# Query bias moved into the matmul, and a reordered head and tail, in a fused group-norm and linear-attention block

## The chip, the cores and the metric

The kernel runs on one NeuronCore of one Trainium2 chip. The metric is the device time of one execution in microseconds, the median of several runs. Five engines work side by side, each through its own instructions in order: TensorE (PE in the profile; PEld is its weight load), VectorE (DVE), ScalarE (ACT), GpSimd (POOL) and SyncE (SP), which here only issues transfers. They wait for each other on semaphores.

## The reference

The input is x, 16 images of 64 channels and 16 x 16 pixels in fp32. What is computed, with the parts that matter here:

```python
x = x + block(_gn(x))                    # _gn: group norm without parameters, 32 groups of 2 channels

def block(x):
    res = x
    xn = group_norm(x, gn1_w, gn1_b, 32)
    q, k, v = split(einsum('oc,bchw->bohw', qkv_w, xn) + qkv_b)   # 128 rows each: 8 heads of 16
    q_norm = softmax(q * 16 ** -0.5, axis=pixels)
    k_norm = softmax(k, axis=channels of a head)
    context = einsum('bhdn,bhen->bhde', k_norm, v)
    out = einsum('bhde,bhdn->bhen', context, q_norm)
    out = einsum('oc,bchw->bohw', out_w, out) + out_b
    return group_norm(out, gn2_w, gn2_b, 1) + res
```

The softmax over pixels of q is unchanged by a constant added to a whole row of q, so the bias of q has no effect on q_norm. Both kernels rest on exact arithmetic like this only where they say so; the kernel before works with the maximum of q without its bias and adds and subtracts the bias again in the shift of the exponential.

## The kernel before

Two images form a pair p (0 to 7); their 2 x 64 channels fill the 128 partitions. Everything for a pair stays on the chip: one load (in four transfers: pair 0, pair 1, pairs 2 and 3, pairs 4 to 7), one store of 128 KB. There is no loop in the machine's sense. The order of every engine is written out by hand, in one function per step, called with p; each step begins with its semaphore waits, and an instruction that waits holds up all that stands behind it on its engine.

The steps of a pair, with the engine that does them:

- Statistics. For most pairs VectorE does `raw_stats(p)` and `channel_moments(p)` (lines 674 to 680); for the pairs in `SUMMED` ScalarE does a sum and a square per pair instead (`raw_sums`, `raw_squares`, lines 354 to 380). `group_average(g)` on TensorE and `group_variance(g)` on VectorE follow, for the groups of pairs 0; 1; 2 and 3; 4 to 7. GpSimd raises to the power -1/2 (`first_rstd`, `group_rstd`), and `affine(p)` writes the normalised input xn.
- Projections on TensorE: `keys(p)` and `values(p)` (pixels by channels; a bias by `add_bias`, one single-pass matmul per image with 64 rows, then fp32 matmuls) and `queries(p)` (channels by pixels, no bias matmul).
- Keys: `key_max` and `key_shift` on VectorE, `key_exp` on ScalarE, `key_sums` as a tree of additions on GpSimd (for the last pair `last_key_sums` on VectorE), `key_norm` and `scale_values` on VectorE, which multiplies the values instead of the keys.
- Queries: `query_max` and `query_shift` on VectorE, `query_exp` on ScalarE with the row sum beside it, `query_norm` (a reciprocal) on VectorE.
- `context(p)` on TensorE, `mask_context(p)` on VectorE keeps the blocks of the heads, `folds(p)` on TensorE multiplies them with the output weights, `fold_copy(p)` on ScalarE scales the result, `means(p)` and `outputs(p)` on TensorE.
- Second norm: `minus_mean` on VectorE, `squares` and `centred` on ScalarE, `variance` on TensorE, `variance_eps` on VectorE, `gn2_scale` on GpSimd, `output_scale` and `finish` on VectorE; SyncE stores.

PSUM is full: one bank each for keys and values of each image, two for the queries, and two, `o_ps[0]` and `o_ps[1]`, that the pairs use in turn for contexts, folds, outputs and (up to pair 4) the variance; the last pair uses a bank of the keys. `warm_up(n, to)` (line 476) is n single-pass matmuls of ones with 512 columns into a place that is written anew afterwards; `WARM` holds the counts of the four calls. They compute nothing that is used.

The order falls into a head (pairs 0 and 1, and what the later pairs need), a loop over i = 2 to 6 in which each engine works on pairs i+1 down to i-3, and a tail (from `folds(5)` on TensorE, `key_max(7)` on VectorE, `fold_copy(5)` on ScalarE). A turn of the loop on TensorE is: folds(i-2), queries(i), means and outputs(i-2), keys(i+1), context(i-1), values(i), variance(i-2).

Of the kernel before, what the change touches and what calls it, by code (L numbers as in the profile page):

```python
# [5 lines left out]
F32 = mybir.dt.float32  # L6
F32R = mybir.dt.float32r
# [21 lines left out]

GN1_W, GN1_B, OUT_B, GN2_W, GN2_B, LOW_ROW, Q_B, PARAMS = range(8)  # L30

# [10 lines left out]

SUMMED = ((2, 4), (5, 8))

WARM = (7, 5, 3, 6)


def attention_kernel(nc, x, params, weights, b_qkv, matrices, out):
    ctx = ExitStack()
    with ctx:  # L50
        def sb(name, shape, dt=F32):
            return ctx.enter_context(nc.sbuf_tensor(name, shape, dt))
# [18 lines left out]
        ones = sb("ones", [P, 128], F32R)  # L71
        xjunk = sb("xjunk", [P, 3, PIX])
        wjunk = sb("wjunk", [P, CHANNELS])
# [28 lines left out]
        nqmax = sb("nqmax", [HIDDEN, 2, 2])  # L102
        qshift = sb("qshift", [HIDDEN, 2, 2])
        q_bias = sb("q_bias", [HIDDEN, 1])
        eq = sb("eq", [HIDDEN, 3, 2, PIX])
# [28 lines left out]
        par_in, mats_in, w_in, b_in = (sem(n) for n in ("par_in", "mats_in", "w_in", "b_in"))  # L134
        half_ready, b_zero, ones_ready = sem("half_ready"), sem("b_zero"), sem("ones_ready")
        w_ready, bhigh_ready, b_ready = sem("w_ready"), sem("bhigh_ready"), sem("b_ready")
# [18 lines left out]
        ksum_ready, rks_ready, vs_ready = sem("ksum_ready"), sem("rks_ready"), sem("vs_ready")  # L155
        qmax_ready, qshift_ready, q_bias_ready = sem("qmax_ready"), sem("qshift_ready"), sem("q_bias_ready")
        qexp_ready, rq_ready = sem("qexp_ready"), sem("rq_ready")
        ctx_done, ctxm_ready, fold_done, fold_ready = (
# [63 lines left out]
        def _(pool):  # L222
            nc.gpsimd.memset(ones[:].bitcast(F32), 1.0).then_inc(ones_ready, 1)  # L223
            nc.gpsimd.memset(minus_half[:], -0.5).then_inc(half_ready, 1)

            def first_rstd(g):
# [70 lines left out]
            def residual(p):  # L297
                if not there(p):
# [5 lines left out]

            pool.wait_ge(par_in, DMA)
            nc.gpsimd.tensor_scalar(q_bias[:], par[:, Q_B:Q_B + 1], QSCALE, None,
                                    ALU.mult).then_inc(q_bias_ready, 1)
            pool.wait_ge(half_ready, 1)
# [27 lines left out]
        def _(act):  # L336
# [17 lines left out]
            def raw_sums(n):  # L354

                a, b = SUMMED[n]
                act.wait_ge(x_in[load_of(a)], DMA)
                for p in range(a, b):
                    nc.scalar.activation(xjunk[:, p % 3, :], x_sb[:, p, :], ACT.Copy,
                                         accum_out=xsum[:, 0, p:p + 1]).then_inc(xsum_ready, 1)  # L360
                act.wait_ge(xsum_ready, 3 * n + 2)
                nc.scalar.activation(xmv[:, a:b, 0], xsum[:, 0, a:b], ACT.Copy,
                                     scale=1.0 / PIX).then_inc(xmean_ready, 1)
# [8 lines left out]
            def raw_square(p):  # L372
                nc.scalar.activation(xjunk[:, p % 3, :], x_sb[:, p, :], ACT.Square, bias=xmv[:, p, 0:1],
                                     scale=-1.0, accum_out=xsum[:, 1, p:p + 1]).then_inc(xsq_ready, 1)

            def raw_variances(n):
                a, b = SUMMED[n]
                act.wait_ge(xsq_ready, 3 * n + 2)
                nc.scalar.activation(xmv[:, a:b, 1], xsum[:, 1, a:b], ACT.Copy,
                                     scale=1.0 / PIX).then_inc(xvar_ready, 1)  # L380
# [18 lines left out]
            def query_exp(p):  # L399
                if not there(p):  # L400
                    return
                r = p % 2
                act.wait_ge(qshift_ready, p + 1)
                wait(act, out_done, p - 2)
                wait(act, rq_ready, p - 2)
                for image in range(2):
                    last = nc.scalar.activation(eq[:, p % 3, image, :], q_ps[:, image, 0, :], ACT.Exp,  # L407
                                                bias=qshift[:, r, image:image + 1],
                                                accum_out=qs[:, p % 3, image:image + 1])
                last.then_inc(qexp_ready, 1)  # L410
# [44 lines left out]
            for i in range(2, PAIRS - 1):  # L455
                fold_copy(i - 2)
                key_exp(i)
                affine(i + 2)
                squares(i - 2)
                centred(i - 2)  # L460
                query_exp(i)
            fold_copy(PAIRS - 3)
            key_exp(PAIRS - 1)
            squares(PAIRS - 3)
            centred(PAIRS - 3)
            query_exp(PAIRS - 1)
            fold_copy(PAIRS - 2)
# [7 lines left out]
        def _(pe):  # L475
# [63 lines left out]
            def queries(p):  # L539
                if not there(p):  # L540
                    return
                r = p % 2
                wait(pe, qexp_ready, p)
                pe.wait_ge(w_ready, 1)
                for image in range(2):
                    nc.tensor.matmul(q_ps[:, image, 0, :], w_f[rows(image), Q], xn[rows(image), p % 3, :],  # L546
                                     start=True, stop=True, skip_group_check=True).then_inc(q_done[image], 1)

# [91 lines left out]
            context(0)  # L640
            group_average(3)
            keys(2)
            values(1)
            for i in range(2, PAIRS - 1):
# [8 lines left out]
            folds(PAIRS - 3)  # L653
            queries(PAIRS - 1)
            means(PAIRS - 3)
            outputs(PAIRS - 3)
            values(PAIRS - 1)
            context(PAIRS - 2)
            context(PAIRS - 1)
# [11 lines left out]
        def _(dve):  # L671
# [6 lines left out]
            def channel_moments(p):  # L678
                dve.wait_ge(xstat_ready, min(p, 2) + 1)
                nc.vector.bn_aggr(xmv[:, p, :], xstat[:, p, :]).then_inc(xmv_ready, 1)  # L680

# [80 lines left out]
            def query_max(p):  # L762
                if not there(p):
                    return
                for image in range(2):
                    dve.wait_ge(q_done[image], p + 1)
                wait(dve, qshift_ready, p - 1)
                nc.vector.tensor_reduce(nqmax[:, p % 2, :], q_ps[:, :, 0, :], AX.X, ALU.max,  # L768
                                        negate=True).then_inc(qmax_ready, 1)

            def query_shift(p):

                if not there(p):
                    return
                r = p % 2
                dve.wait_ge(qmax_ready, p + 1)
                wait(dve, q_bias_ready, 1)
                wait(dve, qexp_ready, p - 1)
                nc.vector.tensor_scalar(qshift[:, r, :], nqmax[:, r, :], q_bias[:], q_bias[:], ALU.subtract,  # L779
                                        ALU.add).then_inc(qshift_ready, 1)  # L780

# [96 lines left out]
            group_coefficients(1)  # L878
            affine(1)
            key_max(0)  # L880
            key_shift(0)
            query_max(0)
            query_shift(0)
            group_variance(2)
            key_max(1)
            key_shift(1)
            key_norm(0)
            scale_values(0)
            raw_stats(4)
# [36 lines left out]
            mask_context(PAIRS - 1)  # L926
            finish(PAIRS - 4)
            variance_eps(PAIRS - 3)
# [41 lines left out]
```

## Time and profile before

| | |
|---|---|
| time, median of 3 runs | 53.06 us (52.83 to 53.14) |
| time of the profiled execution | 52.83 us |
| its span | 50.9 us |
| granted clock of TensorE, mean | 0.989 |
| busy: PE, PEld | 42.7 us (84%), 30.7 us (60%) |
| busy: DVE, ACT, POOL | 41.2 us (81%), 34.2 us (67%), 29.2 us (57%) |
| moved by DMA | 2.66 MB |

The span is the time from the first to the last event of the profiled execution; its time as a run is 1.9 us more. A busy share is an average over the three stages. Two instructions of one engine may overlap by a little: the next one can start before the record of the one before ends. TensorE's records overlap much more, as its matmuls are pipelined, so for TensorE the distance from one start to the next says what a group costs, and not the length of the record.

### The profile page before, as it was taken

Reading aid. Unit: us, or ns where it says so; the run is one execution under the profiler, and the core shown is the slowest. Engines: PE = TensorE matmul, PEld = TensorE weight load, DVE = VectorE, ACT = ScalarE, POOL = GpSimd, SP = SyncE. Lnnn points to the kernel's source line nnn. Section 1 sums busy time; section 2 is a strip of 40 time slices with the busy share of each in tenths; the row PEclk is TensorE's granted clock in tenths of the full one; section 3 lists DMA queues with packets and bytes.
Section 4 is the critical chain, followed back from the end, with each engine's and each line's share of the span. In section 5 each row is a group of like instructions: output and inputs, shape, how many; then the busy total and the mean of one; then the engine's idle time right before and its main releaser. Section 6 shows DMA issues by size and latency. Waiting matters only on the chain. (4 is left out here: it accounts for less than half of the span.)

```text
span 50.9 us, 1569 instructions
## 1 busy us (share of the span) xinstructions
PE 42.7 (84%) x495; PEld 30.7 (60%) x495; DVE 41.2 (81%) x138; ACT 34.2 (67%) x115; POOL 29.2 (57%) x66
## 2 busy tenths in 40 slices
PE   2999959789999499999999999999999977795000
PEld 2769647646498339866875883986687556634000
DVE  2057999999999998989999999999999696643830
ACT  0184699999788098867958949876494475568300
POOL 3010670058996988899894874984783880032600
PEclk9999999999999999999999999999999999999995
DMA  0598950000000000000030030030020000031133
GB/s 0 136 208 284 363 201 0 0 0 0 0 0 19 0 0 0 6 0 0 5 111 0 0 109 0 0 103 13 0 71 32 6 0 0 0 110 47 62 103 103
DMA packets 2688, 2.66 MB, mean 52 GB/s; under 512 B 244, under 2 KB 2680, under 8 KB 2680
## 3 DMA queue, kind: packets, MB, share of 16 engines
q1 hardware_dynamic: 2528, 2.49, 15.7%
q10 hardware_dynamic: 152, 0.08, 0.6%
q8 instruction: 4, 0.07, 0.5%
q14 instruction: 4, 0.03, 0.2%
HBM read 1.52 MB, written 1.05 MB: 50 GB/s over the span
## 5 line engine op out<-in xcount | busy, mean ns | idle before, releaser
L275 POOL TENSOR_TENSOR tree<-ek 128x256 f32<-128x256 f32 x7 | 5.1, 724 | 5.7 <-ACT ek L397 5.7
L407 ACT ACTIVATE eq<-q_ps,qshift 128x256 f32<-128x256 f32 x16 | 7.4, 474 | 0.9 <-DVE qshift L779 0.9
L294 POOL TENSOR_TENSOR orstd<-ve,minus_half 128x1 f32<-128x1 f32 x8 | 4.4, 553 | 6.2 <-DVE ve L847 6.2
L420 ACT ACTIVATE fold<-o_ps,rq 128x65 f32<-128x65 f32 x14 | 3.6, 311 | 4.8 <-PE o_ps L582 4.8
L478 PE MATMUL q_ps<-ones 128*128 128x512 f32 x12 | 5.1, 579 | 1.0 <-POOL ones L223 1.0
L546 PE MATMUL q_ps<-xn,w_all 64*128 64x256 f32 x32 | 5.5, 421 | 0.3 <-ACT eq L407 0.3
L804 DVE TENSOR_TENSOR vs<-v_ps,rks 128x512 f32<-128x512 f32 x8 | 5.5, 689 | 0.2
L750 DVE TENSOR_REDUCE kmx<-k_ps 128x32 f32<-128x512 f32 x8 | 5.4, 675 | 0.2 <-PE k_ps L512 0.2
L759 DVE TENSOR_TENSOR ek<-k_ps,kmx 128x512 f32<-128x512 f32 x8 | 5.5, 682 | 0.1
L512 PE MATMUL k_ps<-w_all,xn 64*128 64x128 f32 x64 | 5.0, 274 | 0.5 <-DVE xn L724 0.5
L768 DVE TENSOR_REDUCE nqmax<-q_ps 128x2 f32<-128x512 f32 x8 | 5.4, 673 | 0.0
L431 ACT ACTIVATE osq<-o_ps,nb 128x256 f32<-128x256 f32 x7 | 3.3, 474 | 2.8 <-PE o_ps L605 2.0
L397 ACT ACTIVATE ek<-ek 128x512 f32<-128x512 f32 x8 | 5.0, 624 | 0.0
L568 PE MATMUL o_ps<-ek,vs 128*64 128x64 f32 x112 | 4.8, 228 | 0.1
L512 PE MATMUL v_ps<-w_all,xn 64*128 64x128 f32 x64 | 4.9, 271 | 0.0
L512 PEld LDWEIGHTS k_ps<-w_all,xn 64*128 64x128 f32 x64 | 4.3, 187 | 0.9 <-issue 0.9
L568 PEld LDWEIGHTS o_ps<-ek,vs 128*64 128x64 f32 x112 | 3.8, 137 | 1.3 <-DVE vs L804 0.6
L605 PE MATMUL o_ps<-eq,fold 128*64 128x256 f32 x28 | 4.4, 394 | 0.0
L302 POOL TENSOR_SCALAR skip<-x_sb,coef_p,rest 128x256 f32<-128x256 f32 x8 | 4.4, 554 | 0.0
L277 POOL TENSOR_TENSOR tree<-tree 128x128 f32<-128x128 f32 x7 | 4.0, 575 | 0.5
L478 PEld LDWEIGHTS q_ps<-ones 128*128 128x128 f32 x12 | 3.3, 295 | 1.6 <-POOL ones L223 1.0
L512 PEld LDWEIGHTS v_ps<-w_all,xn 64*128 64x128 f32 x64 | 4.3, 187 | 0.0
(96 smaller groups left out, 100.1 us busy)
## 6 DMA issues: line engine op xcount, KB each, us to landing
out_dram<-res SPq DMA_DIRECT2D x8, 128.0 KB, 1.7
x_sb<-x_dram SPq DMA_DIRECT2D x1, 512.0 KB, 4.9
x_sb<-x_dram SPq DMA_DIRECT2D x2, 128.0 KB, 2.4
x_sb<-x_dram SPq DMA_DIRECT2D x1, 256.0 KB, 4.0
w_all<-weights_dram SPq DMA_DIRECT2D x1, 224.0 KB, 3.8
mats<-matrices_dram SPq DMA_DIRECT2D x1, 160.0 KB, 4.8
par_avg<-params_dram ACTq DMA_DIRECT2D x1, 67.5 KB, 2.5
brow<-b_qkv_dram ACTq DMA_DIRECT2D x1, 6.0 KB
```

What stands on the lines that cost most here:

```text
L275: nc.gpsimd.tensor_tensor(tree[:], e[:, :, 0:8], e[:, :, 8:16], ALU.add).then_inc(tree_step, 1)
L294: nc.gpsimd.tensor_tensor(orstd[:, r:r + 1], ve[:, r:r + 1], minus_half[:, 0:1], ALU.pow).then_inc(gn2_ready, 1)
L397: nc.scalar.activation(ek[:, r, :], ek[:, r, :], ACT.Exp).then_inc(kexp_ready, 1)
L407: last = nc.scalar.activation(eq[:, p % 3, image, :], q_ps[:, image, 0, :], ACT.Exp, bias=qshift[:, r, image:image + 1], accum_out=qs[:, p ...
L478: nc.tensor.matmul(to, ones[:], ones[:].unsqueeze(1).broadcast_to([P, 4, 128]), start=True, stop=True, skip_group_check=True)
L512: ins = nc.tensor.matmul(to[:, image, 0, chunk, :], xn[rows(image), p % 3, chunk * 128:(chunk + 1) * 128], w_f[rows(image), part], start=( ...
L546: nc.tensor.matmul(q_ps[:, image, 0, :], w_f[rows(image), Q], xn[rows(image), p % 3, :], start=True, stop=True, skip_group_check=True).the ...
L568: ins = nc.tensor.matmul(context_of(p)[part, image, :], vs[:, r, cols], ek[:, r, cols], start=(image == 0 and chunk == 0), stop=(chunk == ...
L750: nc.vector.tensor_reduce(kmx[:].rearrange("p (i b) -> p i b", i=2), parts_of(k_ps), AX.X, ALU.max).then_inc(kmax_ready, 1)
L759: nc.vector.tensor_tensor(per_head(ek[:, r, :]), parts_of(k_ps), spread(kmx[:]), ALU.subtract).then_inc(ksub_ready, 1)
L768: nc.vector.tensor_reduce(nqmax[:, p % 2, :], q_ps[:, :, 0, :], AX.X, ALU.max, negate=True).then_inc(qmax_ready, 1)
L804: nc.vector.tensor_tensor(per_head(vs[:, r, :]), parts_of(v_ps), spread(rks[:]), ALU.mult).then_inc(vs_ready, 1)
```

## The change

The bias of q is now added in PSUM: `queries(p)` first multiplies the split bias (stationary) with a tile `scales` that is filled with 16 ** -0.5, and the fp32 matmuls add to it. `query_shift`, `q_bias` and their column of the parameters go; the exponential takes the negated maximum as it is. Pair 5 goes from ScalarE's statistics to VectorE's. On VectorE `raw_stats(4)` moves ahead of `key_max(0)`, `group_variance(2)` behind `key_shift(1)`. On TensorE `values(1)` comes before `keys(2)`. In the tail the order changes on all three engines, and two blocks of warm-up matmuls, of 2 and 4, come in. ScalarE's scratch output goes to `osq` and `oc` instead of `xjunk`.

```diff
-GN1_W, GN1_B, OUT_B, GN2_W, GN2_B, LOW_ROW, Q_B, PARAMS = range(8)
+GN1_W, GN1_B, OUT_B, GN2_W, GN2_B, LOW_ROW, PARAMS = range(7)
...
-SUMMED = ((2, 4), (5, 8))
+SUMMED = ((2, 4), (6, 8))
 
-WARM = (7, 5, 3, 6)
+WARM = (7, 5, 3, 6, 2, 4)
...
+            nc.gpsimd.memset(scales[:].bitcast(F32), QSCALE).then_inc(scales_ready, 1)
...
-            pool.wait_ge(par_in, DMA)
-            nc.gpsimd.tensor_scalar(q_bias[:], par[:, Q_B:Q_B + 1], QSCALE, None,
-                                    ALU.mult).then_inc(q_bias_ready, 1)
...
# ScalarE, query_exp(p)
-                act.wait_ge(qshift_ready, p + 1)
+                act.wait_ge(qmax_ready, p + 1)
...
-                                                bias=qshift[:, r, image:image + 1],
+                                                bias=nqmax[:, r, image:image + 1],
...
# ScalarE, the tail
+            key_exp(PAIRS - 1)
             fold_copy(PAIRS - 3)
-            key_exp(PAIRS - 1)
+            query_exp(PAIRS - 1)
             squares(PAIRS - 3)
             centred(PAIRS - 3)
-            query_exp(PAIRS - 1)
             fold_copy(PAIRS - 2)
...
# TensorE, queries(p)
                 wait(pe, qexp_ready, p)
+                pe.wait_ge(b_ready, 1)
                 pe.wait_ge(w_ready, 1)
+                pe.wait_ge(scales_ready, 1)
+                for image in range(2):
+                    nc.tensor.matmul(q_ps[:, image, 0, :], bsplit[rows(image), Q], scales[rows(image), 0:PIX],
+                                     start=True, stop=False, skip_group_check=True)
                 for image in range(2):
                     nc.tensor.matmul(q_ps[:, image, 0, :], w_f[rows(image), Q], xn[rows(image), p % 3, :],
-                                     start=True, stop=True, skip_group_check=True).then_inc(q_done[image], 1)
+                                     start=False, stop=True, skip_group_check=True).then_inc(q_done[image], 1)
...
# TensorE, the head and the tail
             group_average(3)
+            values(1)
             keys(2)
-            values(1)
...
             folds(PAIRS - 3)
             queries(PAIRS - 1)
+            pe.wait_ge(ve_ready, PAIRS - 3)
+            warm_up(WARM[4], o_of(PAIRS - 2))
+            context(PAIRS - 2)
+            values(PAIRS - 1)
             means(PAIRS - 3)
             outputs(PAIRS - 3)
-            values(PAIRS - 1)
-            context(PAIRS - 2)
+            warm_up(WARM[5], k_ps[:, 1, :, :, :].rearrange("p u c d -> p (u c) d"))
             context(PAIRS - 1)
             folds(PAIRS - 2)
             variance(PAIRS - 3)
...
# VectorE, query_max(p)
-                wait(dve, qshift_ready, p - 1)
+                wait(dve, qexp_ready, p - 1)
...
-            def query_shift(p):
...
-                nc.vector.tensor_scalar(qshift[:, r, :], nqmax[:, r, :], q_bias[:], q_bias[:], ALU.subtract,
-                                        ALU.add).then_inc(qshift_ready, 1)
...
# VectorE, the head
             affine(1)
+            raw_stats(4)
             key_max(0)
             key_shift(0)
             query_max(0)
-            query_shift(0)
-            group_variance(2)
             key_max(1)
             key_shift(1)
+            group_variance(2)
             key_norm(0)
             scale_values(0)
-            raw_stats(4)
+            raw_stats(5)
             channel_moments(4)
+            channel_moments(5)
             query_max(1)
-            query_shift(1)
             group_variance(3)
...
# VectorE, the loop and the tail
                 minus_mean(i - 2)
-                query_shift(i)
                 finish(i - 3)
                 query_norm(i - 1)
 
             key_max(PAIRS - 1)
             mask_context(PAIRS - 3)
+            variance_eps(PAIRS - 4)
             key_shift(PAIRS - 1)
             key_norm(PAIRS - 2)
             scale_values(PAIRS - 2)
+            query_max(PAIRS - 1)
             query_norm(PAIRS - 2)
-            variance_eps(PAIRS - 4)
             last_key_sums()
+            key_norm(PAIRS - 1)
             minus_mean(PAIRS - 3)
-            key_norm(PAIRS - 1)
-            query_max(PAIRS - 1)
             scale_values(PAIRS - 1)
-            query_shift(PAIRS - 1)
-            output_scale(PAIRS - 4)
             mask_context(PAIRS - 2)
             query_norm(PAIRS - 1)
             mask_context(PAIRS - 1)
+            output_scale(PAIRS - 4)
             finish(PAIRS - 4)
```

## Rows read from the trace of the kernel before

**Rows 1.** Busy time and granted clock, 17.3 to 38.5 us: length, PE, PEld, DVE, ACT, POOL, PEclk, DMA

```profile
17.30:38.50 21.20, 21.12 (x290) 15.24 (x290) 20.33 (x59) 16.40 (x54) 16.95 (x37) 1.00 0.08 27
```

**Rows 2.** TensorE's timeline, one turn: start us, us, line, operation, out<-in, shapes, count

```profile
30.04 0.45 PE L582 MATMUL o_ps<-w_all,ctxm 64*64 64x65 f32 x8
30.42 0.70 PE L546 MATMUL q_ps<-xn,w_all 64*128 64x256 f32 x4
31.13 0.28 PE L593 MATMUL o_ps<-fold,qs 128*64 128x1 f32 x4
...
32.59 0.69 PE L568 MATMUL o_ps<-ek,vs 128*64 128x64 f32 x16
33.20 0.39 PE L502 MATMUL v_ps<-bsplit,ones 64*128 64x256 f32 x2
...
33.96 0.38 PE L620 MATMUL o_ps<-ssq,mats 128*128 128x1 f32 x2
34.28 0.45 PE L582 MATMUL o_ps<-w_all,ctxm 64*64 64x65 f32 x8
```

**Rows 3.** The same view, queries of pairs 0 and 1

```profile
8.30 0.61 PE L546 MATMUL q_ps<-xn,w_all 64*128 64x256 f32 x4
...
11.57 0.70 PE L546 MATMUL q_ps<-xn,w_all 64*128 64x256 f32 x4 [0.25 <-ACT eq L407]
```

**Rows 4.** The same view, six warm-up matmuls, and the last of them alone

```profile
12.20 1.66 PE L478 MATMUL o_ps<-ones 128*128 128x512 f32 x6
...
13.46 0.40 PE L478 MATMUL o_ps<-ones 128*128 128x512 f32 x1
```

**Rows 5.** ScalarE's timeline, the fold copy of the same turn

```profile
30.56 0.52 ACT L420 ACTIVATE fold<-o_ps,rq 128x65 f32<-128x65 f32 x2 [0.72 <-PE o_ps L582]
```

**Rows 6.** TensorE's timeline, the head

```profile
9.59 0.38 PE L502 MATMUL k_ps<-bsplit,ones 64*128 64x256 f32 x2 [0.36 <-DVE ek L759]
9.81 0.61 PE L512 MATMUL k_ps<-w_all,xn 64*128 64x128 f32 x8
...
15.13 0.39 PE L502 MATMUL k_ps<-bsplit,ones 64*128 64x256 f32 x2
...
15.71 0.36 PE L502 MATMUL v_ps<-bsplit,ones 64*128 64x256 f32 x2
...
17.31 0.45 PE L582 MATMUL o_ps<-w_all,ctxm 64*64 64x65 f32 x8 [0.78 <-DVE ctxm L823]
```

**Rows 7.** TensorE's timeline, folds of pair 5 and of pair 7

```profile
38.53 0.45 PE L582 MATMUL o_ps<-w_all,ctxm 64*64 64x65 f32 x8
...
44.04 0.45 PE L582 MATMUL k_ps<-w_all,ctxm 64*64 64x65 f32 x8
```

**Rows 8.** VectorE's timeline, the head

```profile
10.37 0.15 DVE L688 TENSOR_TENSOR dev<-xmv,o_ps 128x2 f32<-128x2 f32 x1
...
10.94 0.48 DVE L704 TENSOR_SCALAR pow_in<-gvar 128x2 f32<-128x2 f32 x1
...
11.53 0.68 DVE L750 TENSOR_REDUCE kmx<-k_ps 128x32 f32<-128x512 f32 x1
...
13.23 0.69 DVE L804 TENSOR_TENSOR vs<-v_ps,rks 128x512 f32<-128x512 f32 x1
13.84 0.42 DVE L676 BATCH_NORM_STATS2 xstat<-x_sb 128x6 f32<-128x256 f32 x1
...
16.39 0.67 DVE L750 TENSOR_REDUCE kmx<-k_ps 128x32 f32<-128x512 f32 x1
```

**Rows 9.** VectorE's timeline, end of the loop and tail

```profile
34.38 0.16 DVE L847 TENSOR_SCALAR ve<-o_ps 128x1 f32<-128x1 f32 x1
...
37.84 0.68 DVE L759 TENSOR_TENSOR ek<-k_ps,kmx 128x512 f32<-128x512 f32 x1
...
38.81 0.69 DVE L804 TENSOR_TENSOR vs<-v_ps,rks 128x512 f32<-128x512 f32 x1
...
43.61 0.17 DVE L813 RECIPROCAL rq<-qs 128x2 f32<-128x2 f32 x1 [0.77 <-ACT eq L407]
```

More of the change, by code:

```diff
@@ L71, in attention_kernel @@
         ones = sb("ones", [P, 128], F32R)
-        xjunk = sb("xjunk", [P, 3, PIX])
+        scales = sb("scales", [P, PIX], F32R)
         wjunk = sb("wjunk", [P, CHANNELS])
@@ L102, in attention_kernel @@
         nqmax = sb("nqmax", [HIDDEN, 2, 2])
-        qshift = sb("qshift", [HIDDEN, 2, 2])
-        q_bias = sb("q_bias", [HIDDEN, 1])
         eq = sb("eq", [HIDDEN, 3, 2, PIX])
@@ L134, in attention_kernel @@
         par_in, mats_in, w_in, b_in = (sem(n) for n in ("par_in", "mats_in", "w_in", "b_in"))
-        half_ready, b_zero, ones_ready = sem("half_ready"), sem("b_zero"), sem("ones_ready")
+        half_ready, b_zero, ones_ready, scales_ready = sem("half_ready"), sem("b_zero"), sem("ones_ready"), sem("scales_ready")
         w_ready, bhigh_ready, b_ready = sem("w_ready"), sem("bhigh_ready"), sem("b_ready")
@@ L155, in attention_kernel @@
         ksum_ready, rks_ready, vs_ready = sem("ksum_ready"), sem("rks_ready"), sem("vs_ready")
-        qmax_ready, qshift_ready, q_bias_ready = sem("qmax_ready"), sem("qshift_ready"), sem("q_bias_ready")
-        qexp_ready, rq_ready = sem("qexp_ready"), sem("rq_ready")
+        qmax_ready, qexp_ready, rq_ready = sem("qmax_ready"), sem("qexp_ready"), sem("rq_ready")
         ctx_done, ctxm_ready, fold_done, fold_ready = (
@@ L358, in raw_sums @@
                 for p in range(a, b):
-                    nc.scalar.activation(xjunk[:, p % 3, :], x_sb[:, p, :], ACT.Copy,
+                    nc.scalar.activation(osq[:, p % 2, :], x_sb[:, p, :], ACT.Copy,
                                          accum_out=xsum[:, 0, p:p + 1]).then_inc(xsum_ready, 1)
-                act.wait_ge(xsum_ready, 3 * n + 2)
+                act.wait_ge(xsum_ready, 2 * n + 2)
                 nc.scalar.activation(xmv[:, a:b, 0], xsum[:, 0, a:b], ACT.Copy,
@@ L372, in raw_square @@
             def raw_square(p):
-                nc.scalar.activation(xjunk[:, p % 3, :], x_sb[:, p, :], ACT.Square, bias=xmv[:, p, 0:1],
+                nc.scalar.activation(oc[:, p % 2, :], x_sb[:, p, :], ACT.Square, bias=xmv[:, p, 0:1],
                                      scale=-1.0, accum_out=xsum[:, 1, p:p + 1]).then_inc(xsq_ready, 1)
@@ L377, in raw_variances @@
                 a, b = SUMMED[n]
-                act.wait_ge(xsq_ready, 3 * n + 2)
+                act.wait_ge(xsq_ready, 2 * n + 2)
                 nc.scalar.activation(xmv[:, a:b, 1], xsum[:, 1, a:b], ACT.Copy,
@@ L678, in channel_moments @@
             def channel_moments(p):
-                dve.wait_ge(xstat_ready, min(p, 2) + 1)
-                nc.vector.bn_aggr(xmv[:, p, :], xstat[:, p, :]).then_inc(xmv_ready, 1)
+                dve.wait_ge(xstat_ready, p + 1 if p < 2 else p - 1)
+                ins = nc.vector.bn_aggr(xmv[:, p, :], xstat[:, p, :])
+                if p != 4:
+                    ins.then_inc(xmv_ready, 1)
             def group_variance(g):
@@ L766, in query_max @@
                     dve.wait_ge(q_done[image], p + 1)
-                wait(dve, qshift_ready, p - 1)
+                wait(dve, qexp_ready, p - 1)
                 nc.vector.tensor_reduce(nqmax[:, p % 2, :], q_ps[:, :, 0, :], AX.X, ALU.max,
                                         negate=True).then_inc(qmax_ready, 1)
-            def query_shift(p):
[L773 to L778, printed above, removed]
-                nc.vector.tensor_scalar(qshift[:, r, :], nqmax[:, r, :], q_bias[:], q_bias[:], ALU.subtract,
-                                        ALU.add).then_inc(qshift_ready, 1)
             def key_norm(p):
@@ L949 @@
     low_row = np.where(c % 64 < 32, 0.0, -1.0).astype(np.float32)
-    params = np.stack([np.concatenate([arr["L0_conv_" + n]] * 2) for n in names] + [low_row, arr["L0_conv_qkv_b"][:HIDDEN]], axis=1)
+    params = np.stack([np.concatenate([arr["L0_conv_" + n]] * 2) for n in names] + [low_row], axis=1)
     group = (c[:, None] // GROUP_CH == c[None, :] // GROUP_CH) / GROUP_CH
```

## The prediction

> **What bounds the kernel now.** I read the page for the shares of the engines, then the busy time by stage, then the timelines of TensorE, VectorE and ScalarE. From the first head-masked fold at 17.3 us to the last one of the loop at 38.5 us, TensorE is busy for 21.12 of 21.20 us at a granted clock of 1.00, and VectorE for 20.33 [rows 1]. Which of the two leads is seen in one turn of the loop [rows 2]: TensorE goes folds, queries, means and outputs with keys, context, values, variance, folds, and the next turn begins 34.28 - 30.04 = 4.24 us later. I find one opening in it. The queries of pair 1, which nobody holds up at their end, occupy TensorE for 12.20 - 11.57 = 0.63 us [rows 3, 4], those in the loop for 31.13 - 30.42 = 0.71 [rows 2]: the means after them wait for the fold copy on ScalarE, which ends at 30.56 + 0.52 = 31.08 [rows 5]. So 0.08 us a turn are free there, nothing elsewhere. VectorE has gaps in its turn and follows. Whatever delays the first folds therefore delays the end in full, and whatever is added to a turn beyond those 0.08 us is paid five times.
>
> There are three stages: the head up to folds(0) at 17.31 [rows 6], where VectorE's order decides; the loop, where TensorE does; and the tail from folds(5) at 38.53 to folds(7) at 44.04 [rows 7], where both alternate. From folds(7) on the work is the same in both kernels, so its shift is the shift of the end.
>
> **Head.** VectorE loses two query shifts, gets one more pair's statistics (pair 5 leaves ScalarE), and does those of pair 4 ahead of key_max(0). The statistics took 0.42 us [rows 8]; the next instruction of this engine starts some 0.08 us before its predecessor ends, so key_shift(0) is 0.34 late. Keys(1) on TensorE wait for it: 9.59 becomes 9.93. They are done 9.81 + 0.61 - 9.59 = 0.83 us after their start [rows 6], at 10.76, and with about 0.1 us for the wait on two semaphores key_max(1) starts at 10.86. Before, group_variance(2) filled this gap; now it stands behind key_shift(1), and VectorE idles about 0.45 us. From key_max(1) to scale_values(0) were 13.23 - 11.53 = 1.70 us [rows 8]; group_variance(2) now lies between. It occupied 11.53 - 10.37 = 1.16 us, but one instruction in it, at 10.94, lasted 0.48 where its neighbour of the same size at 10.37 took 0.15, so I take 0.84. scale_values(0) comes at 10.86 + 1.70 + 0.84 = 13.40, 0.17 late.
>
> That 0.48 is where GpSimd was in the first addition of its key-sum tree. The Trainium skill, "SBUF — State Buffer", says of its shared port pair (table of terms) that VectorE and GpSimd arbitrate for it and the loser blocks for the whole instruction; by that rule the late place is free, as GpSimd then waits for just this result. Without it the head would be 0.32 us worse; the row bears it out for the old place.
>
> Context(0) follows those values, and with it all of TensorE: the matmuls at 15.13 start at 15.30. There the order is swapped. Values(1) now take 15.71 - 15.13 = 0.58 us [rows 6] first, so keys(2) start at 15.88, are done 0.83 later and seen at 16.81. VectorE, which reached key_max(2) at 16.39 without a pause [rows 8], now waits for them: 0.42 late. mask_context(0) and folds(0) follow it. I take +0.43 us (folds(0) at 17.74). The ends: +0.17 if only the late values count, +0.75 if the long instruction stays long. What ScalarE saves (one sum, one square) and what GpSimd saves (q_bias) lies in front of waits; the memset of `scales` is made 7 us before its first reader. They are nothing, in either direction.
>
> **Loop.** Query_shift goes (VectorE, not the bound: nothing), and the bias enters as one single-pass pair of matmuls with 64 rows and 256 columns per turn. The same shape in the key bias occupies 9.81 - 9.59 = 0.22 us [rows 6]. It comes ahead of queries of the same tiling, which then needn't expose their first weight load: queries behind such matmuls were busy for 0.61 us instead of 0.70 [rows 3]. The slot becomes 0.63 + 0.22 - 0.09 = 0.76 against 0.71, +0.05 a turn, for turns 2 to 6 +0.25 us. The ends are 0 (it all fits beside the fold copy) and 5 x (0.85 - 0.71) = 0.70 if nothing overlaps. The waits added on `b_ready` and `scales_ready` are long satisfied.
>
> **Tail, on TensorE.** Durations from [rows 2]: folds 0.38; means with outputs 32.59 - 31.13 less 0.76 for keys = 0.70; context 0.61; keys or values 0.76; variance 0.32. The warm-up matmuls: six of them start over 13.46 - 12.20 = 1.26 us [rows 4], 0.25 apart, and the last holds up the next group for about as long as a 256-column group does plus its drain, 0.32. Two cost 0.57, four 1.08. The new order from folds(5) is folds 0.38, queries with bias 0.76, two warm-ups 0.57, context(6) 0.61, values(7) 0.76, means and outputs(5) 0.70, four warm-ups 1.08, context(7) 0.61, folds(6) 0.38, variance(5) 0.32, folds(7): 6.17 us of uninterrupted TensorE, where 44.04 - 38.53 = 5.51 have passed before [rows 7]. Without its warm-ups the list is 4.52, so the old tail held about 1.1 us of idling, and 1.65 us of warm-ups are put in.
>
> Changing the tiling costs time here: the loop's weight loads start only after the matmuls before them have drained. The Trainium skill, "TensorEngine Tiling (Array Packing)", Key Properties, has the rule that a change of tiling mode, not of the tile alone, drains TensorE. Both blocks of warm-ups stand between groups of another tiling; by that rule each brings a drain (my 0.32), without it they cost 0.50 and 1.00 and the tail is 0.15 us shorter.
>
> **Tail, on VectorE.** variance_eps(4) moves ahead of key_shift(7). ve of pair 3 came at 34.38, 0.42 us after the variance matmuls at 33.96 [rows 2, 9]; those of pair 4 lie 0.32 before folds(5), so VectorE can't pass this wait before 0.10 us after folds(5), while it had key_shift(7) at 37.84, 0.69 before folds(5) [rows 7, 9]. Behind it queue key_shift(7), key_norm(6), scale_values(6). With 0.08 for ve and 38.81 - 37.84 = 0.97 from key_shift to scale_values [rows 9], whose result takes 0.69 more, context(6) can start 0.05 later, 1.89 us after folds(5); TensorE comes to it after 1.71. This wait adds 0.18. The next, scale_values(7), stands behind minus_mean(5), which needs outputs(5): its values are there about 5.1 us after folds(5), when TensorE comes to context(7) at 5.20; no wait, but no slack. key_exp(7) ahead of fold_copy(5) delays that copy to some 2.0 us after folds(5), long before means(5) at 3.3. query_exp(7) now ends around 3.5, before variance(5) needs its bank at 6.0, and query_norm(7) no longer holds up mask_context(7), which stands right behind it: it came at 43.61 after 0.77 us of waiting for the exponential [rows 9]. That is the gain of the new order, and TensorE's longer list swallows it. Tail: 6.17 + 0.18 - 5.51 = +0.84 us; ends +0.5 (warm-ups without drain, wait covered) and +1.2 (values(7) late as well).
>
> **Sum.** 0.43 + 0.25 + 0.84 = +1.52 us. The profiled execution took 52.83 us with a span of 50.9; its run is the lowest of three, the median is 53.06. On its own time the sum gives 54.35, on the median 54.6; I predict 54.4.
>
> **Rivals.** (1) *The exponential leaves the chain*, faster. mask_context(7) could follow context(7) at once; with TensorE's list not filled up, it would come about 0.6 us earlier, at 52.2 to 52.4 us. It decides where the warm-ups and the late vs fit into the 1.1 us of idling; for it speaks that wait of 0.77 us, against it 1.65 us of warm-ups. Chance 8%. (2) *Head and tail cancel*: the query shifts taken off VectorE pull the head ahead by as much as the tail loses, no change at 53.0. That needs key_max(1) and key_max(2) without waits; 6%. (3) *Only the tail costs*: the head's waits are covered and the bias fits beside the fold copy: +0.84, 53.7 to 53.9; for it, VectorE's work in the head does shrink. 14%. (4) *The bias is paid in full* in each turn, and the values of pair 7 are late: +2.0 to 2.3, 54.9 to 55.1; 12%. My forecast has 60%. The range 53.6 to 55.0 takes in the forecast with its bounds, (3) and most of (4). A difference of 0.5% is about what a measurement of this kernel tells from none; faster is (1), the same is (2), slower the rest: 8%, 6%, 86%.
>
> **What would show it.** Right: VectorE idle by 0.4 us or more before key_max(1) and again before key_max(2); folds(0) at about 17.7; turns of 4.29 us with TensorE without gaps; ve of pair 4 ahead of an idle VectorE of some 0.8 us and key_shift(7) after folds(5); 6.3 us between folds(5) and folds(7). Wrong: folds(0) at or before 17.3, turns of 4.24 or of 4.38, context(7) starting on a wait that the four warm-ups merely fill, or folds(7) less than 5.5 us after folds(5). What would overturn the sign is warm-ups that cost nothing because vs of pair 7 is later than they are in both kernels.

## The result, and the profile after

The changed kernel is slower: 54.72 us (median of 4 runs, 54.72 to 55.77) against 52.95 of the kernel before in the same runs, a ratio of 1.033 (95% interval 1.028 to 1.038), forecast 54.4. Here and below a ratio leaves out runs that lie over 1.5% above the fastest of their kernel, as the one at 55.77 us does, while the times are medians of all runs unless the text says otherwise. Its profiled execution took 54.70 us with a span of 52.9, against 52.83 and 50.9.

First the busy time in the loop, the line that answers to [rows 1] (stretch, its length, PE, PEld, DVE, ACT, POOL, granted clock, DMA share, GB/s):

```profile
17.80:39.10 21.30, 21.28 (x300) 15.74 (x300) 19.38 (x52) 16.34 (x54) 16.19 (x37) 1.00 0.09 28
```

TensorE is again without gaps (21.28 of 21.30 us) at the full clock, and VectorE now does 19.38 us of work where it had 20.33. The work taken off VectorE is real, and it was taken off an engine that does not set the pace here. TensorE's timeline of the changed kernel answers to [rows 2, 6, 7]:

```profile
17.82 0.45 PE L582 MATMUL o_ps<-w_all,ctxm 64*64 64x65 f32 x8 [1.07 <-DVE ctxm L817]
...
30.64 0.45 PE L582 MATMUL o_ps<-w_all,ctxm 64*64 64x65 f32 x8
31.02 0.39 PE L543 MATMUL q_ps<-scales,bsplit 64*128 64x256 f32 x2
...
31.77 0.28 PE L593 MATMUL o_ps<-fold,qs 128*64 128x1 f32 x4
...
34.91 0.45 PE L582 MATMUL o_ps<-w_all,ctxm 64*64 64x65 f32 x8
...
39.18 0.45 PE L582 MATMUL o_ps<-w_all,ctxm 64*64 64x65 f32 x8
...
40.31 0.73 PE L473 MATMUL o_ps<-ones 128*128 128x512 f32 x2
41.10 0.69 PE L568 MATMUL o_ps<-ek,vs 128*64 128x64 f32 x16
...
43.17 1.19 PE L473 MATMUL k_ps<-ones 128*128 128x512 f32 x4
44.67 0.69 PE L568 MATMUL k_ps<-ek,vs 128*64 128x64 f32 x16 [0.30 <-DVE vs L798]
...
45.98 0.45 PE L582 MATMUL k_ps<-w_all,ctxm 64*64 64x65 f32 x8
```

Three distances say where the time went. Folds(0) start at 17.82 instead of 17.31: +0.51 us in the head. A turn takes 34.91 - 30.64 = 4.27 us instead of 4.24, and folds(5) come at 39.18 instead of 38.53: +0.14 more in five turns. From folds(5) to folds(7) pass 45.98 - 39.18 = 6.80 us instead of 5.51: +1.29 in the tail. That is 1.94 us of the 2.0 by which the span grew.

VectorE's timeline of the changed kernel, in the head and in the tail, answers to [rows 8, 9]:

```profile
10.88 0.69 DVE L755 TENSOR_REDUCE kmx<-k_ps 128x32 f32<-128x512 f32 x1 [0.42 <-PE k_ps L507]
...
13.46 0.69 DVE L798 TENSOR_TENSOR vs<-v_ps,rks 128x512 f32<-128x512 f32 x1
...
16.88 0.69 DVE L755 TENSOR_REDUCE kmx<-k_ps 128x32 f32<-128x512 f32 x1 [0.33 <-PE k_ps L507]
...
39.29 0.16 DVE L841 TENSOR_SCALAR ve<-o_ps 128x1 f32<-128x1 f32 x1 [0.70 <-PE o_ps L620]
39.37 0.69 DVE L764 TENSOR_TENSOR ek<-k_ps,kmx 128x512 f32<-128x512 f32 x1
...
43.34 0.16 DVE L832 TENSOR_TENSOR nb<-obc,o_ps 128x1 f32<-128x1 f32 x1 [0.66 <-PE o_ps L605]
43.92 0.69 DVE L798 TENSOR_TENSOR vs<-v_ps,rks 128x512 f32<-128x512 f32 x1 [0.42 <-issue]
```

VectorE now idles 0.42 us ahead of key_max(1) and 0.33 ahead of key_max(2), each time for TensorE's keys. In the tail it stands 0.70 us in front of ve of pair 4, with key_shift(7) behind it at 39.37; and minus_mean(5) at 43.34 waits 0.66 us for outputs(5), with scale_values(7) behind it. Between minus_mean(5) and scale_values(7) lie another 0.42 us for which no semaphore is late; the view puts them down to "issue".

### The profile page after: what moved, and what is told of

Read it like the earlier page. It is cut to its first block, busy times and chain, and to the rows that moved or that the text cites. A ratio compares the mean times of both kernels' runs of the same rounds, so it can differ in the third digit from the quotient of the medians.

```text
span 52.9 us, 1603 instructions
## 1 busy us (share of the span) xinstructions
PE 44.8 (85%) x517; PEld 32.6 (62%) x517; DVE 40.7 (77%) x132; ACT 33.3 (63%) x111; POOL 28.6 (54%) x66
## 3 DMA queue, kind: packets, MB, share of 16 engines
HBM read 1.52 MB, written 1.05 MB: 48 GB/s over the span
## 4 chain that ended last, share of the span: by engine, by line
PE 62%; DVE 22%; issue 9%; ACT 1%; POOL 0%; DVEq 0%; ACTq 0%; POOLq 0%
PE o_ps L568 8%; PE q_ps L473 6%; PE k_ps L507 6%; PE v_ps L507 6%; PE o_ps L605 6%; PE o_ps L582 4%; PE v_ps L497 4%; PE q_ps L546 4%; DVE vs L798 4%; PE k_ps L497 4%; PE q_ps L543 3%; PE o_ps L620 3%; DVE kmx L755 3%; DVE res L859 2%; PE o_ps L593 2%
## 5 line engine op out<-in xcount | busy, mean ns | idle before, releaser
L402 ACT ACTIVATE eq<-q_ps,nqmax 128x256 f32<-128x256 f32 x16 | 7.4, 472 | 0.5 <-DVE nqmax L773 0.5
L546 PE MATMUL q_ps<-xn,w_all 64*128 64x256 f32 x32 | 4.8, 375 | 0.0
L227 POOL TENSOR_TENSOR rstd<-pow_in,minus_half 128x1 f32<-128x1 f32 (+1 forms) x3 | 1.8, 606 | 4.8 <-DVE pow_in L709 4.7
L384 ACT ACTIVATE xn<-x_sb,coef_b,coef_a 128x256 f32<-128x256 f32 x6 | 3.5, 595 | 1.4 <-POOL coef_b L253 1.4
```

## The experiments

Ratios are to the kernel before, run beside each.

**No warm-ups in the tail.** The forecast had given the tail's loss to TensorE's longer list, 1.65 us of it warm-ups. The two blocks are taken out:

```diff
-WARM = (7, 5, 3, 6, 2, 4)
+WARM = (7, 5, 3, 6, 0, 0)
```

> The changed kernel with both tail blocks of warm-up matmuls at count 0. Theory W (waits): context(6) starts when vs of pair 6 is there (41.10 us), context(7) when vs of pair 7 is there (44.67), and the warm-ups only fill the time before; nothing moves, 54.7 us within 0.1, folds(5) to folds(7) stays at 6.8 us. Theory L (TensorE's list, the forecast's): the warm-ups stand on the path; paid in full they give back 1.65 us (53.1), by the forecast's own gates 0.1 to 0.3 us.

Measured: 54.77 and 54.94 us in the two runs that the ratio takes, 1.035 (1.030 to 1.041), against 1.033 with the warm-ups. Its two other runs took 56.03 and 56.47 us at a mean granted clock of 0.93, where no other run here has less than 0.95; no profile of them shows why. TensorE's timeline of this kernel, folds(5), both contexts and folds(7):

```profile
39.19 0.45 PE L582 MATMUL o_ps<-w_all,ctxm 64*64 64x65 f32 x8
...
41.15 0.69 PE L568 MATMUL o_ps<-ek,vs 128*64 128x64 f32 x16 [0.77 <-issue]
...
44.73 0.69 PE L568 MATMUL k_ps<-ek,vs 128*64 128x64 f32 x16 [1.43 <-DVE vs L798]
...
46.04 0.45 PE L582 MATMUL k_ps<-w_all,ctxm 64*64 64x65 f32 x8
```

All four stand within 0.06 us of where they stood. Taken out alone, the warm-ups give nothing back: context(7) starts when VectorE has the values ready, with or without matmuls ahead of it.

**minus_mean(5) behind scale_values(7).** The other cover of the same gap:

```diff
             key_norm(PAIRS - 1)
-            minus_mean(PAIRS - 3)
             scale_values(PAIRS - 1)
+            minus_mean(PAIRS - 3)
```

> The changed kernel with minus_mean(5) behind scale_values(7) on VectorE, warm-ups kept. Theory W: scale_values(7) no longer waits for outputs(5) and comes 0.38 us after key_norm(7), at 42.7 instead of 43.9; context(7) then starts when the four warm-ups are out, at 44.25 instead of 44.67; about -0.4 us, 54.3. Theory L, or a pause of VectorE's sequencer that belongs to scale_values itself: context(7) stays near 44.67, 54.7.

Measured: 54.37 us, ratio 1.026 (1.023 to 1.030). TensorE's timeline of this kernel:

```profile
39.19 0.45 PE L582 MATMUL o_ps<-w_all,ctxm 64*64 64x65 f32 x8
...
43.18 1.19 PE L473 MATMUL k_ps<-ones 128*128 128x512 f32 x4
44.30 0.69 PE L568 MATMUL k_ps<-ek,vs 128*64 128x64 f32 x16
...
45.61 0.45 PE L582 MATMUL k_ps<-w_all,ctxm 64*64 64x65 f32 x8
```

Context(7) starts at 44.30 with no wait beside it, 44.30 - 43.18 = 1.12 us after the first of the four warm-ups: now these are what it stands behind. The gain is the 0.37 us that they leave. The edit also took the pause of 0.42 us away: scale_values(7) starts at 42.80, 0.46 us after key_norm(7), with no idle time noted. So this run alone does not part the wait from the pause.

**Both.** 

> Both edits together: no tail warm-ups, and minus_mean(5) behind scale_values(7). Theory W: with both covers gone context(7) starts at 43.45 behind vs of pair 7; folds(7) at 44.8 instead of 46.0, -1.2 us, 53.5, though neither edit alone gives more than 0.4. Theory L: the gains of the two single edits add up, and no more.

Measured: 53.72 us, ratio 1.014 (1.011 to 1.017). VectorE's and TensorE's timelines of this kernel:

```profile
42.30 0.35 DVE L781 RECIPROCAL rks<-ks 128x32 f32<-128x32 f32 x1
42.81 0.69 DVE L798 TENSOR_TENSOR vs<-v_ps,rks 128x512 f32<-128x512 f32 x1 [0.15 <-DVE rks L781]
```

```profile
39.16 0.45 PE L582 MATMUL o_ps<-w_all,ctxm 64*64 64x65 f32 x8
...
43.56 0.69 PE L568 MATMUL k_ps<-ek,vs 128*64 128x64 f32 x16 [0.29 <-DVE vs L798]
...
44.86 0.45 PE L582 MATMUL k_ps<-w_all,ctxm 64*64 64x65 f32 x8
```

Context(7) starts at 43.56, folds(7) at 44.86. From folds(5) to folds(7) pass 5.70 us against 6.80 with neither edit, 6.85 and 6.42 with one: the two together give 1.10 us where their single gains add up to 0.33. Two covers of one gap lay over each other. Of the 1.10 us about 0.4 are the pause, and the rest is the wait for outputs(5). The expected -1.2 us came out as -1.0.

**Eight empty instructions.** For the 0.42 us for which nothing is late, VectorE gets eight memsets of one column in its first wait.

> The changed kernel with eight memsets of one element each ahead of VectorE's first wait, where it idles for 1.9 us. They do no work on the path, but move all later instructions of this engine. If the 0.42 us pause in front of scale_values(7), for which no semaphore is late, is the engine's instruction stream being refilled, it goes from this place or moves to another; time 54.3 to 54.8. If it belongs to the waits of scale_values(7), it stays at 0.42 us and the time at 54.7.

Measured: 54.37 us (2 runs), ratio 1.026 (1.022 to 1.031). VectorE's timeline of this kernel:

```profile
15.01 0.69 DVE L776 TENSOR_REDUCE nqmax<-q_ps 128x2 f32<-128x512 f32 x1 [0.31 <-issue]
...
43.36 0.16 DVE L835 TENSOR_TENSOR nb<-obc,o_ps 128x1 f32<-128x1 f32 x1 [0.66 <-PE o_ps L606]
43.56 0.69 DVE L801 TENSOR_TENSOR vs<-v_ps,rks 128x512 f32<-128x512 f32 x1
```

minus_mean(5) waits for outputs(5) as before and stands at 43.36, but scale_values(7) follows 0.20 us later instead of 0.58, and the kernel is 0.35 us faster for work added. No more than that can come of it: context(7) now starts at 44.31, 1.13 us after the first of its four warm-ups, as with minus_mean(5) moved (44.30). A gap with nothing late stands in front of query_max(1) instead, 0.31 us at 15.01, where the changed kernel has none and VectorE had time to spare. So the pause belongs to a place in VectorE's instruction stream and not to its waits. That it is a refill of that stream fits, but no run shows the refill itself.

**variance_eps(4) behind scale_values(6).** The wait that holds up key_shift(7), alone:

```diff
             mask_context(PAIRS - 3)
-            variance_eps(PAIRS - 4)
             key_shift(PAIRS - 1)
             key_norm(PAIRS - 2)
             scale_values(PAIRS - 2)
+            variance_eps(PAIRS - 4)
```

> The changed kernel with variance_eps(4) behind scale_values(6) instead of ahead of key_shift(7). Theory W: the idle 0.7 us ahead of ve go, vs of pair 6 is there 0.8 us earlier, but context(6) then stands behind the first two warm-ups and starts at about 40.95 instead of 41.10; alone it gives 0.1 to 0.2 us, 54.5 to 54.6 (plus or minus the pause of 0.42 us, if it moves). Rival: the misplaced wait is the tail's cost by itself, -0.7 us, 54.0.

Measured: 54.66 us, ratio 1.033 (1.029 to 1.038). VectorE's and TensorE's timelines of this kernel:

```profile
38.60 0.68 DVE L764 TENSOR_TENSOR ek<-k_ps,kmx 128x512 f32<-128x512 f32 x1
...
39.57 0.69 DVE L798 TENSOR_TENSOR vs<-v_ps,rks 128x512 f32<-128x512 f32 x1
```

```profile
39.28 0.45 PE L582 MATMUL o_ps<-w_all,ctxm 64*64 64x65 f32 x8
...
40.41 0.73 PE L473 MATMUL o_ps<-ones 128*128 128x512 f32 x2
41.07 0.69 PE L568 MATMUL o_ps<-ek,vs 128*64 128x64 f32 x16
```

key_shift(7) is 0.77 us earlier, the values for context(6) are ready at 40.26, and context(6) starts at 41.07 all the same, 0.66 us after the first of the two warm-ups. That is 1.79 us after folds(5) instead of 1.92, and folds(7) come 6.67 us after folds(5) instead of 6.80; folds(5) themselves were 0.10 us later in this profile, so little is left in the time. This is the first pair of covers: the misplaced wait and the first block of warm-ups hide each other, as the second wait and the second block do. No run takes out this pair alone; in the run with all repairs context(6) starts 1.19 us after folds(5).

**Keys ahead of values in the head.** 

```diff
             group_average(3)
-            values(1)
             keys(2)
+            values(1)
```

> The changed kernel with keys(2) ahead of values(1) again, as before; nothing else. The forecast's step: VectorE stands 0.33 us before key_max(2) only because values(1) go first on TensorE; that idle time goes, folds(0) comes at 17.5 us instead of 17.82, time 54.4. Rival: the late folds(0) come from VectorE's own order, and the swap is free: 54.7.

Measured: 54.35 us, ratio 1.026 (1.024 to 1.028). VectorE's timeline of this kernel, and TensorE's first folds:

```profile
16.61 0.67 DVE L755 TENSOR_REDUCE kmx<-k_ps 128x32 f32<-128x512 f32 x1
```

```profile
17.53 0.45 PE L582 MATMUL o_ps<-w_all,ctxm 64*64 64x65 f32 x8 [0.65 <-DVE ctxm L817]
```

key_max(2) follows without a wait and folds(0) start at 17.53, 0.29 us earlier. This profile hides a part of the gain: raw_stats(4), which the change put ahead of key_max(0), began at 8.27 us instead of 8.12, because the last load of x took 5.6 us to land and not 5.0. In the next run it begins at 8.13, and folds(0) at 17.41, so the swap is worth about 0.4 us. The forecast had 0.26 for it (0.43 - 0.17).

**All four repairs.** 

> The changed kernel with four edits: keys(2) ahead of values(1), no tail warm-ups, variance_eps(4) behind scale_values(6), minus_mean(5) behind scale_values(7). Theory W: the three covers of the tail are all gone, context(6) starts right behind queries(7), folds(5) to folds(7) about 5.0 us instead of 6.8, and folds(0) at 17.5: 52.7 to 52.9 us, no slower than the kernel before. If much more than 53.1 is measured, a cost of the change is not among those found.

Measured: 52.69 us (10 runs), ratio 0.9965 (0.994 to 0.999). TensorE's timeline of this kernel:

```profile
17.41 0.45 PE L582 MATMUL o_ps<-w_all,ctxm 64*64 64x65 f32 x8 [0.66 <-DVE ctxm L817]
...
38.77 0.45 PE L582 MATMUL o_ps<-w_all,ctxm 64*64 64x65 f32 x8
...
39.96 0.69 PE L568 MATMUL o_ps<-ek,vs 128*64 128x64 f32 x16
...
42.61 0.69 PE L568 MATMUL k_ps<-ek,vs 128*64 128x64 f32 x16 [0.51 <-DVE vs L798]
...
43.92 0.45 PE L582 MATMUL k_ps<-w_all,ctxm 64*64 64x65 f32 x8
```

Folds(0) at 17.41, folds(5) at 38.77, folds(7) 5.15 us later. Four edits that move three steps and drop six matmuls give back the whole loss, 2.0 us, though alone one of them gave nothing, one 0.06, one 0.35 and one 0.37. The pause in front of scale_values(7) is gone here too, and is a part of it.

**The parts of the change on the kernel before.** The head alone:

> The kernel before with the head of the change alone: pair 5 to VectorE's statistics, raw_stats(4) ahead of key_max(0), group_variance(2) behind key_shift(1), values(1) ahead of keys(2); query_shift stays. The step of the forecast: VectorE waits before key_max(2) for keys(2), folds(0) at 17.7 to 17.9 us instead of 17.31, turns of 4.24 us, time +0.5 us (53.5). Rival: the head costs nothing by itself, and the late folds(0) come from the bias matmuls: +0.0 to 0.1.

Measured: 53.66 us, ratio 1.013 (1.006 to 1.019), folds(0) at 17.99 and turns of 4.24 us in its profile. In this profile the loads came later: raw_stats(4) begins at 8.30 us, in the profile after at 8.12, and key_max(0) at 8.65 instead of 8.46. Without these 0.19 us folds(0) would lie at 17.8, where the forecast's step has them. The idle time that was expected ahead of key_max(2) isn't there: with query_shift kept, VectorE reaches it at 17.05, as keys(2) become ready.

The bias of q alone:

> The kernel before with the bias of q as a matmul and without query_shift, nothing else changed. The step of the forecast: turns of 4.27 us instead of 4.24, +0.16 us over five turns; in the head and the tail the missing query_shift gives back some 0.3 us each on VectorE's path, so 52.5 to 52.9 us, no slower than before. Rival: the bias is paid in full in each turn (0.14 us or more a turn), 53.7.

Measured: ratio 0.998 (0.993 to 1.004), but this rests on four of ten runs. They lie on two levels, 52.6 to 52.8 with one at 53.3, and six at 53.6 to 53.7; the median of all ten is 53.60, against 52.98 for the kernel before. Whether the bias alone costs time is therefore open; its profile (53.27 us) shows the parts. The turns are 4.27 us: from its folds(1) to folds(4), 22.27 to 35.10, which excludes the bias paid in full. The tail gives back 0.35 us as expected, 39.38 to 44.54 from folds(5) to folds(7), 5.16 instead of 5.51. The gain expected in the head did not come (folds(0) at 18.00):

```profile
6.11 0.31 ACT L348 ACTIVATE w_all<-w_all 128x128 f32<-128x128 f32 x1 [1.45 <-DMA w_all<-weights_dram]
```

```profile
13.30 0.35 DVE L792 RECIPROCAL rks<-ks 128x32 f32<-128x32 f32 x1 [0.99 <-POOL ks L288]
```

The weights arrived at 6.11 us in this execution, and all of ScalarE's head is later by that; key_norm(0) waits 0.99 us for the key sums. Before, query_shift(0) and the long instruction of [rows 8] filled this time. A VectorE that is ahead only waits longer. That the late folds(0) are the load's is seen beside the better kernel below, whose VectorE has the same head: there the weights came at 5.67, 0.44 us earlier, key_norm(0) 0.39 us earlier and folds(0) 0.47.

The tail alone:

> The kernel before with the tail of the change alone, query_shift(7) right behind query_max(7). Theory W: folds(5) stays at 38.5 us, folds(7) comes 6.7 to 6.9 us later instead of 5.51; +1.2 us, 54.2. The forecast's +0.84 would be 53.8.

Measured: 54.27 us over four runs, ratio 1.017 (1.009 to 1.024) from the two at 53.59 and 54.01. In its profile folds(5) to folds(7) take 6.43 us (39.70 to 46.13), without a pause ahead of scale_values(7): +0.92 us, and not the expected +1.2 or more. What is missing is about the pause, and +0.92 is near the +0.84 that the forecast had for the tail. The profiled execution took 54.87 us, and folds(0) came at 18.49 in it, though the edit touches nothing ahead of them. values(0) on TensorE, in this profile and then in that of the kernel before:

```profile
8.52 1.06 PE L512 MATMUL v_ps<-w_all,xn 64*128 64x128 f32 x8
```

```profile
7.74 0.62 PE L512 MATMUL v_ps<-w_all,xn 64*128 64x128 f32 x8
```

The same eight matmuls start 0.78 us later and take 1.06 us instead of 0.62, though the granted clock reads 1.00 in both profiles there. So this execution's late folds(0) belong to TensorE's pace in the head, and the tail can be read beside them.

**A better kernel.** No bias of q at all, no query_shift, TensorE's order as before, and from the new tail only this:

```diff
# VectorE
             variance_eps(PAIRS - 4)
+            query_max(PAIRS - 1)
             last_key_sums()
             minus_mean(PAIRS - 3)
             key_norm(PAIRS - 1)
-            query_max(PAIRS - 1)
             scale_values(PAIRS - 1)
# ScalarE
             key_exp(PAIRS - 1)
+            query_exp(PAIRS - 1)
             squares(PAIRS - 3)
             centred(PAIRS - 3)
-            query_exp(PAIRS - 1)
```

> The kernel before without query_shift and without any bias of q (a softmax over pixels cancels it), and with one idea of the change's tail done alone: query_max(7) goes into the idle time ahead of last_key_sums, query_exp(7) ahead of squares(5), while TensorE's order stays. Expected: no bias, no shift: folds(0) 0.3 to 0.5 us earlier, turns of 4.24 us; mask_context(7) no longer waits for the exponential, folds(5) to folds(7) 4.9 us instead of 5.5; together 51.9 to 52.2 us. Rival: the head's gain is lost at the first wait of TensorE, and the tail is bound by folds and fold copies: 52.7 or more.

Measured: 52.44 us (9 runs), ratio 0.991 (0.988 to 0.994), faster than both. TensorE's and VectorE's timelines of this kernel:

```profile
17.53 0.45 PE L579 MATMUL o_ps<-w_all,ctxm 64*64 64x65 f32 x8 [0.94 <-DVE ctxm L820]
...
38.73 0.45 PE L579 MATMUL o_ps<-w_all,ctxm 64*64 64x65 f32 x8
...
43.70 0.45 PE L579 MATMUL k_ps<-w_all,ctxm 64*64 64x65 f32 x8
```

```profile
39.95 0.69 DVE L765 TENSOR_REDUCE nqmax<-q_ps 128x2 f32<-128x512 f32 x1
...
43.16 0.29 DVE L820 TENSOR_TENSOR ctxm<-k_ps,mats 128x128 f32<-128x128 f32 x1 [0.42 <-PE k_ps L565]
```

query_max(7) fills the idle time behind ve, mask_context(7) follows context(7) at 43.16 instead of 43.70, and folds(5) to folds(7) take 4.97 us. In the head nothing is gained (17.53), as the rival said and as in the bias run: key_norm(0) waits 0.60 us for the key sums. The weights came 0.25 us later than in the profile before, which is about what folds(0) are late by (0.22).

> The kernel before without query_shift and bias of q, with query_max(7) and query_exp(7) early (as the last run but one of this kind, 52.4), and pair 5 moved from ScalarE's statistics to VectorE's, both raw_stats(4) and raw_stats(5) in the 0.6 us in which VectorE waits for the key sums ahead of key_norm(0). Expected: key_exp(0) on ScalarE no longer late, folds(0) at 17.2 to 17.4 us instead of 17.53, 52.1 us. Rival: TensorE's group average is the head's bound, nothing gained, 52.4.

Measured: 52.94 us (12 runs), ratio 0.998 (0.996 to 1.000), a step back of 0.5 us. VectorE's and GpSimd's timelines of this kernel:

```profile
10.50 0.74 DVE L703 TENSOR_SCALAR pow_in<-gvar 128x2 f32<-128x2 f32 x1
...
13.34 0.33 DVE L786 RECIPROCAL rks<-ks 128x32 f32<-128x32 f32 x1
...
42.11 0.69 DVE L803 TENSOR_TENSOR vs<-v_ps,rks 128x512 f32<-128x512 f32 x1 [0.36 <-PE o_ps L565]
```

```profile
10.48 0.73 POOL L275 TENSOR_TENSOR tree<-ek 128x256 f32<-128x256 f32 x1 [3.31 <-ACT ek L394]
```

key_exp(0) is earlier, and with it GpSimd's first addition: the instruction on 2 elements that began beside it took 0.74 us and ended when the addition did. The two statistics that should have filled a gap then pushed key_norm(0) to 13.34, where it had been at 12.91 in the run before. That makes the expected gain of the head a loss, but a small one: folds(0) at 17.64 instead of 17.53.

Most of the step back is in the tail, which the edit doesn't touch: folds(5) to folds(7) take 5.29 us (38.87 to 44.16) instead of 4.97. scale_values(7) starts 0.71 us after key_norm(7), in the run before 0.39, after 0.36 us idle. The view names context(6), but the program doesn't wait for it there, and in the run before scale_values(7) started at 41.65, in the middle of context(6) (41.29 to 41.98). Nothing that it waits for is late, so this looks like the pause again, brought to this place by two more instructions in VectorE's stream. That it is the same pause was not tested.

## Why the prediction was right or wrong

**The head: right in mechanism, the parts mis-sized.** +0.43 forecast, +0.51 measured. key_shift(0) is late by the statistics, VectorE idles before key_max(1) (0.45 forecast, 0.42 measured, at 10.88, two hundredths from the forecast place), scale_values(0) come at 13.46 (forecast 13.40) and key_max(2) at 16.88 (16.81). The idle time before key_max(2) is 0.33 us, where the forecast wanted 0.4 or more. Without the swap folds(0) come at 17.41, so the statistics and group_variance(2) cost 0.10 us (0.17 forecast) and the swap about 0.4 (0.26). The instruction of 0.48 us did become short: 0.17 us at its new place. There the Trainium skill, "SBUF — State Buffer" (Terms, shared port pair), was followed. The trace agrees: at the old place the instruction ended at 11.42, GpSimd's addition at 11.39, and in the last run above it took 0.74 us beside GpSimd's 0.73.

**The loop: right in mechanism, a little too large.** The slot of the queries with their bias is 31.77 - 31.02 = 0.75 us (0.76 forecast, 0.71 before). Five turns gave +0.14 instead of +0.25, as a turn grew by 0.03 and not 0.05.

**The tail: the sign right, the size and half of the cause wrong.** +0.84 forecast, +1.29 measured. The durations were good: 39.18 to 41.10 is 1.92 us (1.89), two warm-ups cost 0.66 (0.57), four 1.12 (1.08). The Trainium skill, "TensorEngine Tiling (Array Packing)", Key Properties, has a drain at such changes of tiling. Both costs lie above the 0.50 and 1.00 us that the forecast had without a drain, so the trace agrees, though no run puts the same matmuls between groups of one tiling.

The step that failed is the one on the second wait: "its values are there about 5.1 us after folds(5), when TensorE comes to context(7) at 5.20; no wait, but no slack". The values were there at 44.61, 5.43 us after folds(5), and context(7) at 5.49. About 0.36 us of that is the pause in VectorE's instruction stream (44.61 against 44.25 with the eight memsets), which no row of before could place; without it the 5.1 would have held. The 5.20 doesn't come out of the forecast's own list, which gives 4.86 + 0.18 = 5.04; TensorE was done with the warm-ups at 43.17 + 1.12 = 44.29, or 5.11. So the list took 0.12 us more than forecast, the first wait 0.05 less, and the second, put at nothing, took 0.38.

With this the sentence that TensorE's longer list swallows the gain is only half true: taken out, the list's warm-ups give nothing back. Two chains of nearly one length set the tail. One is TensorE's list. The other goes across the engines: variance(4), ve(4), key_shift(7), vs(6), context(6), values(7), outputs(5), nb(5), vs(7), context(7), and the warm-ups lie in its gaps and just short of them. I had worked out both lengths, 1.71 against 1.89 and 5.20 against 5.1, and then put the loss on the list because the sum was made along it.

**The sum.** The time came 0.3 us above the forecast, in range, and part of that closeness is luck. The span grew by 2.0 us where +1.52 was forecast. The loop was 0.11 us too large against 0.08 too small in the head, and the median of the kernel before lies 0.12 above its profiled execution, which brings the difference of the times down to 1.77.

**The rivals.** (1) would have needed what the repairs do: with the warm-ups gone, both waits moved and the swap undone, the early exponential pays, and 52.7 us are measured. (2) and (3) needed VectorE without waits in the head, and it waits 0.42 and 0.33 us. (4), the bias paid in full, is excluded by the turns of 4.27; the late values of pair 7 in it are what came.

## What to carry to other kernels

When two items cover the same gap, a wait and some filler, taking out either shows nothing, and the gain appears only with both: test them together before calling one free. In an engine that runs in order, ask of each instruction moved forward what it waits for, not how long it takes; 0.16 us of variance_eps held up a chain by 0.8. A step moved ahead also brings its own wait along: raw_stats(4) in front of key_max(0) made the head wait for the last load of x where that came late. And take a step off an engine only where that engine ends the wait: in the loop VectorE lost a microsecond of work here, and the kernel gained nothing.

## What the runs showed of the hardware that was not expected

VectorE can pause for about 0.42 us between two instructions with nothing late on any semaphore. It did so in front of scale_values(7) in all four profiles in which as many VectorE instructions stand ahead of it as in the changed kernel (0.42, 0.43, 0.42 and 0.43 us). Eight empty instructions ahead take it from this place, a gap of 0.31 us appears in front of query_max(1), and the kernel is 0.35 us faster. A comparison of two orders that differ by a few instructions can be off by that much; the tail alone was, and the last run above seems to have been.

The head depends on when the loads arrive, and each head on another load. ScalarE took up the weights between 5.23 and 6.26 us in the profiles here. In the changed kernel that cost nothing up to 5.84 (folds(0) at 17.83 with 5.23, at 17.80 with 5.84); there the last load of x counts, and where it landed after 5.6 us and not 5.0 to 5.3, raw_stats(4) began 0.10 to 0.18 us later. With VectorE's head as before but without query_shift, 0.44 us in the weights went with 0.47 us in folds(0).

The runs of one kernel fell on two levels 0.9 us apart, with little between them, and the kernel before has a few runs on such a level too (two of 18 at 54.2 to 54.3 us, five of 23 at 53.6 to 53.7). That the loads make the levels is not shown. One profile lies on an upper level, that of the tail alone, and there it is TensorE's slower pace in the first 10 us; whether the others are like it is not shown either.
